# A fused cross-attention and top-2 expert kernel: the residual sum itself is transposed for the router, pair by pair, with router weights centred once

**Profiler page.** The page is one execution under the profiler, slowest core; times in us unless marked ns, Lnnn a source line. Parts: engine busy times, 40 slices in busy tenths (PEclk is TensorE's granted clock), DMA queues, the critical chain, the costliest instruction groups (busy, mean ns, idle before and its releaser), DMA issues.

```text
span 122.7 us, 2538 instructions
## 1 busy us (share of the span) xinstructions
PE 100.7 (82%) x826; PEld 83.7 (68%) x826; DVE 90.8 (74%) x291; ACT 58.6 (48%) x162; POOL 61.7 (50%) x73
## 2 busy tenths in 40 slices
PE   6969999996986599999999999999994999940000
PEld 2334447872452489999999999999994999930000
DVE  5758993849867298899998998889993988641191
ACT  0375193077510385655566666665554455400160
POOL 7560000050009784888887788888887543341050
PEclk9999999999999999999999999999999999997555
DMA  2999999802200111121111121111122200102924
GB/s 66 296 371 421 426 419 412 353 13 94 77 5 21 43 43 45 35 53 35 57 44 48 43 64 43 51 43 43 43 47 44 43 24 21 43 24 47 287 76 124
DMA packets 7023, 13.77 MB, mean 112 GB/s; under 512 B 1153, under 2 KB 4354, under 8 KB 7010
## 3 DMA queue, kind: packets, MB, share of 16 engines
q1 hardware_dynamic: 4560, 9.73, 21.5%
q0 software_dynamic: 1472, 3.02, 9.4%
q10 hardware_dynamic: 978, 0.86, 2.2%
HBM read 11.05 MB, written 2.56 MB: 111 GB/s over the span
## 4 chain that ended last, share of the span: by engine, by line
PE 66%; DMA 14%; DVE 8%; issue 3%; ACT 3%; POOL 3%; DVEq 0%; SPq 0%; ACTq 0%
PE ps L846 16%; PE ps L854 16%; PE ps L842 15%; PE ps L742 7%; DMA results_dram<-y,dst_i 5%; DMA cc<-results_dram 3%; PE ps L789 3%; DMA xg<-tokens_dram,src_i 3%; DMA xs<-x 3%; PE ps L832 2%; PE ps L775 2%; PE ps L776 2%; PE ps L804 2%; POOL rstd L308 2%; PE ps L824 1%
## 5 line engine op out<-in xcount | busy, mean ns | idle before, releaser
L419 ACT ACTIVATE act<-ps,ws 128x128 f32<-128x128 f32 x92 | 33.5, 367 | 23.4 <-PE ps L842 17.6
L707 DVE SCALAR_TENSOR_TENSOR hT<-ps,ws,act 128x128 f32<-128x128 f32 x92 | 31.2, 349 | 9.1 <-ACT act L419 3.7
L846 PE MATMUL ps<-xT,ws 128*128 128x128 f32 x184 | 36.0, 277 | 1.9 <-DVE hT L707 1.9
L842 PE MATMUL ps<-xT,ws 128*128 128x128 f32 x184 | 35.6, 275 | 0.0
L325 POOL DMA_INDIRECT results_dram<-y,dst_i x23 | 26.4, 1146 | 15.5 <-DVE y L697 11.2
L320 POOL DMA_INDIRECT xg<-tokens_dram,src_i x23 | 25.7, 1116 | 15.4 <-DVE src_i L670 8.7
L846 PEld LDWEIGHTS ps<-xT,ws 128*128 128x128 f32 x184 | 27.9, 192 | 2.5 <-DVE hT L707 2.4
L842 PEld LDWEIGHTS ps<-xT,ws 128*128 128x128 f32 x184 | 27.9, 192 | 0.0
L677 DVE COPY ws<-w_all 128x1672 f32 x23 | 24.1, 1050 | 1.0 <-DVE expert_i L673 0.9
L854 PE MATMUL ps<-ws,hT 128*128 128x128 f32 x184 | 24.4, 276 | 0.4 <-DVE y L697 0.4
L854 PEld LDWEIGHTS ps<-ws,hT 128*128 128x128 f32 x184 | 22.4, 192 | 0.6 <-DVE y L697 0.6
(11 more groups left out here) (127 smaller groups left out, 85.9 us busy)
## 6 DMA issues: line engine op xcount, KB each, us to landing
w_all<-wpack SPq DMA_DIRECT2D x8, 836.0 KB, 13.1
cc<-ctxn SPq DMA_DIRECT2D x2, 256.0 KB, 4.9
cc<-ctxT SPq DMA_DIRECT2D x1, 512.0 KB, 6.4
tokens_dram<-xn SPq DMA_DIRECT2D x2, 256.0 KB, 2.0
cc<-results_dram SPq DMA_DIRECT2D x2, 256.0 KB, 4.4
cc<-results_dram ACTq DMA_DIRECT2D x2, 256.0 KB, 4.8
out<-xn SPq DMA_DIRECT2D x4, 128.0 KB, 1.8
xg<-tokens_dram,src_i POOLq DMA_INDIRECT x23, 3.0
```

Of the source, the lines that this page charges most:

```text
L419: sc.activation(act[:, t % 2, c, :], gate_of(FC * t + c), ACT.Gelu, bias=ws[:, t % SLOTS, 2 * F + c:2 * F + c + 1]).then_inc(act_done, 1)
L707: v.scalar_tensor_tensor(out=hT[:, t % 2, c, :], in0=up_of(FC * t + c), scalar=ws[:, t % SLOTS, 2 * F + FC + c:2 * F + FC + c + 1], in1=ac ...
L842: pe.matmul(gate_of(k), ws[:, w, c * P:(c + 1) * P], xT[:, q, :], start=True, stop=True).then_inc(gate_ps, 1)
L846: pe.matmul(up_of(k), ws[:, w, F + c * P:F + (c + 1) * P], xT[:, q, :], start=True, stop=True).then_inc(up_ps, 1)
```

**Old kernel.**

- median of 3 runs: 126.72 us (124.86, 127.02, 126.72)
- profiled execution: its time / its span: 124.47 us / 122.7 us
- busy share of the span: PE 82%, PEld 68%, VectorE 74%, GpSimd 50%, ScalarE 48%
- chain that ended last, by engine: PE 66%, DMA 14%, VectorE 8%, issue 3%, ScalarE 3%, GpSimd 3%
- the same chain, largest lines: L846 16%, L854 16%, L842 15% (expert matmuls), L742 7% (`warm`)
- costs of one: copy PSUM to SBUF 128x256 (L383) 375 ns; `rstd` on GpSimd (L308) 1014 ns

**Computes.**

```python
# channel attention: 4 heads of 32 channels; scores are 32x32 per head, summed over the 128 positions
q  = layernorm(x)
att(w, b) = softmax((q*wq+bq)^T (ctx*wk+bk) * 128**-0.5) applied to (ctx*wv+bv)
x1 = x + 2.0 * (att(global weights) + att(local weights)) * wp + bp
# top-2 routing to 8 experts, on the normed residual sum
xn2   = layernorm(x1)
probs = softmax(xn2 @ router_w.T)            # 8 logits per token
gates = the two largest probs, 0 elsewhere
out   = x1 + sum_e gates[e] * (w2[e] @ (gelu(wg[e] @ xn2 + bg[e]) * (w1[e] @ xn2 + b1[e])) + b2[e])
```

**Modification.** The router weights are centred over the channels once, early (`RWSUM`, `rwc`), so the logits need no subtraction of the mean of each token: the residual sum is copied by ScalarE to SBUF pair by pair (`x1`), the pairs are transposed and multiplied with `rwc`, and VectorE takes its moments from the copy. The order on TensorE goes by pairs of batches. The normed tokens `xn2` are made by ScalarE from `x1` with scale and bias; GpSimd makes the bias (`nmr`). VectorE takes over the copies of the context into `c33` from ScalarE; ScalarE makes `bc` and `vT` earlier, ahead of the exponentials; the factor `2*wp` is applied in the multiplication by the reciprocal sums. The counts and places of `warm` change, and so do PSUM banks. Declarations of semaphores are left out of the diff.

```diff
-        xc = xn
...
+        wp2 = sb("wp2", [D, 1])
+        rwc = sb("rwc", [D, E])
...
         G = [ps[:, g, 0:GB * (HD + 1)].rearrange("p (b j) -> p b j", j=HD + 1) for g in range(GN)]
-        CSUM = [ps[:, 4 + g, 0:GB * HD].rearrange("p (b j) -> p b j", j=HD) for g in range(GN)]
...
-        ATT = [ps[:, 4:6, 0:2 * D].rearrange("p k (b d) -> p k b d", d=D),
-               ps[:, 7, :].rearrange("p (k b d) -> p k b d", k=2, d=D)]
-        ATT_BANKS = ((4, 0, 2), (5, 2, 2), (7, 4, 4))
-        XCT = [ps[:, i, 0:2 * D].rearrange("p (b d) -> p b d", d=D) for i in range(B // 2)]
+        CSUM = [ps[:, 2 + g, 0:GB * HD].rearrange("p (b j) -> p b j", j=HD) for g in range(GN)]
...
+        ATT_BANKS = (4, 5, 2, 3)
+        ATT = [ps[:, n, 0:2 * D].rearrange("p (b d) -> p b d", d=D) for n in ATT_BANKS]
+        XCT = [ps[:, n, 0:2 * D].rearrange("p (b d) -> p b d", d=D) for n in (0, 1, 7, 0)]
+        RWSUM = ps[:, 7, 0:E]
         LOGIT = [ps[:, 6, g * GB * E:(g + 1) * GB * E].rearrange("p (b e) -> p b e", e=E) for g in range(GN)]
...
-            inverse_root(2)
-            inverse_root(3)
+            for g in range(GN):
+                inverse_root(GN + g)
+                pool.wait_ge(mean_done, GN + g + 1)
+                pool.wait_ge(rstd_done, GN + g + 1)
+                gs = slice(g * GB, (g + 1) * GB)
+                pool.tensor_tensor(nmr[:, gs], mean[:, gs], rstd[:, gs], ALU.mult).then_inc(nmr_done, 1)
...
-            for g in range(GN):
-                gs = slice(g * GB, (g + 1) * GB)
-                sc.wait_ge(c_in[g], 16)
-                sc.copy(c33[:, gs, :, 0:HD], cn[:, gs, :].rearrange("p b (h j) -> p b h j", h=H)).then_inc(c33_done, 1)
             sc.wait_ge(small_in, 16)
...
+            def context_sums(g):
+                sc.wait_ge(csum_ps, g + 1)
+                for m in range(2):
+                    sc.mul(bc[:, m, g * GB:(g + 1) * GB], CSUM[g], col[:, 2 + m:3 + m]).then_inc(bc_done, 1)
...
+            context_sums(0)
             for g in range(GN):
...
                                   scale=rstd[:, b:b + 1]).then_inc(xn_act, 1)
-            for g in range(GN):
-                sc.wait_ge(csum_ps, g + 1)
-                for m in range(2):
-                    sc.mul(bc[:, m, g * GB:(g + 1) * GB], CSUM[g], col[:, 2 + m:3 + m]).then_inc(bc_done, 1)
-            for g in range(GN):
-                sc.wait_ge(s_done, g + 1)
-                sc.activation(s[:, g], s[:, g], ACT.Exp, scale=SCALE).then_inc(exp_done, 1)
+            context_sums(1)
             sc.wait_ge(cT_in, 16)
...
                               scale=col[:, 5 + m:6 + m]).then_inc(vT_done, 1)
+            for g in range(GN):
+                sc.wait_ge(s_done, g + 1)
+                sc.activation(s[:, g], s[:, g], ACT.Exp, scale=SCALE).then_inc(exp_done, 1)
             for g in range(GN):
...
                             sT[hs, g].rearrange("p m b d -> p (m b) d")).then_inc(blk_act, 1)
-            for g in range(GN):
-                for i in (2 * g, 2 * g + 1):
-                    sc.wait_ge(xcT_ps, i + 1)
-                    sc.copy(xcT[:, 2 * i:2 * i + 2, :], XCT[i]).then_inc(xcT_sb, 1)
...
-                sc.wait_ge(xc_done, g + 1)
-                sc.copy(pairs_of(x1, g), ATT[g]).then_inc(x1_done, 1)
-            for g in range(GN):
-                sc.wait_ge(rstd_done, GN + g + 1)
...
+            def first_residual(i):
+                sc.wait_ge(att_ps, i + 1)
+                sc.copy(x1[:, 2 * i:2 * i + 2, :], ATT[i]).then_inc(x1_done, 1)
...
+            def transposed_residual(i):
+                sc.wait_ge(xcT_ps, i + 1)
+                sc.copy(xcT[:, 2 * i:2 * i + 2, :], XCT[i]).then_inc(xcT_sb, 1)
...
+            first_residual(0)
+            for i in range(1, 4):
+                first_residual(i)
+                transposed_residual(i - 1)
+            transposed_residual(3)
+            for g in range(GN):
+                sc.wait_ge(nmr_done, GN + g + 1)
                 for b in range(g * GB, (g + 1) * GB):
-                    sc.mul(xn2[:, b, :], xc[:, b, :], rstd[:, b:b + 1]).then_inc(xn2_done, 1)
+                    sc.activation(xn2[:, b, :], x1[:, b, :], ACT.Identity, bias=nmr[:, b:b + 1],
+                                  scale=rstd[:, b:b + 1]).then_inc(xn2_done, 1)
             for g in range(GN):
...
-            def moments(g):
+            def moments(g, of_mean):
...
                 after(k)
-                v.tensor_scalar(part(mean, g), part(mean, g), 0.5, None, ALU.mult).then_inc(mean_done, 1)
...
-            def variances():
-                both(lambda g: v.scalar_tensor_tensor(out=part(half, g), in0=part(half, g), scalar=0.25,
+                v.tensor_scalar(part(mean, g), part(mean, g), of_mean, None, ALU.mult).then_inc(mean_done, 1)
...
+            def variance(g):
+                after(last[g])
+                last[g] = mark(v.scalar_tensor_tensor(out=part(half, g), in0=part(half, g), scalar=0.25,
                                                       in1=part(half, g), op0=ALU.mult, op1=ALU.mult))
-                for g in range(GN):
-                    after(last[g])
-                    v.scalar_tensor_tensor(out=part(var, g), in0=part(var, g), scalar=1.0 / D, in1=part(half, g),
-                                           op0=ALU.mult, op1=ALU.add).then_inc(var_done, 1)
+                after(last[g])
+                v.scalar_tensor_tensor(out=part(var, g), in0=part(var, g), scalar=1.0 / D, in1=part(half, g),
+                                       op0=ALU.mult, op1=ALU.add).then_inc(var_done, 1)
...
             for g in range(GN):
-                moments(g)
-            variances()
+                moments(g, 0.5)
+                variance(g)
...
             v.tensor_scalar(bq_sum[:], col[:, 2:4], float(P), None, ALU.mult).then_inc(factors, 1)
-            for g in range(GN):
+            v.tensor_scalar(wp2[:], col[:, 4:5], 2.0, None, ALU.mult).then_inc(factors, 1)
+            v.wait_ge(rw_ps, 1)
+            v.scalar_tensor_tensor(out=rwc[:], in0=RWSUM, scalar=-1.0 / D, in1=rw, op0=ALU.mult, op1=ALU.add).then_inc(rwc_done, 1)
+            for g in range(GN):
+                gs = slice(g * GB, (g + 1) * GB)
+                v.wait_ge(c_in[g], 16)
+                v.tensor_copy(c33[:, gs, :, 0:HD], cn[:, gs, :].rearrange("p b (h j) -> p b h j", h=H)).then_inc(c33_done, 1)
                 normed(g)
...
-            v.wait_ge(factors, 1)
+            v.wait_ge(factors, 2)
             for g in range(GN):
...
-            both(lambda g: v.tensor_scalar(rsum[:, g], rsum[:, g], col[:, 4:5], 2.0, ALU.mult, ALU.mult))
             for g in range(GN):
                 after(last[g])
-                v.tensor_tensor(flat(s, g), flat(s, g), over(rsum, g), ALU.mult).then_inc(attn_done, 1)
+                v.scalar_tensor_tensor(out=flat(s, g), in0=flat(s, g), scalar=wp2[:], in1=over(rsum, g),
+                                       op0=ALU.mult, op1=ALU.mult).then_inc(attn_done, 1)
             for g in range(GN):
...
             for g in range(GN):
-                for k in range(2):
-                    v.wait_ge(att_ps, (1, 2, 3, 3)[2 * g + k])
+                for i in (2 * g, 2 * g + 1):
+                    v.wait_ge(x1_done, i + 1)
                     for j in range(2):
-                        ins = v.bn_stats(stats[:, g * GB + 2 * k + j, :], ATT[g][:, k, j, :])
+                        ins = v.bn_stats(stats[:, 2 * i + j, :], x1[:, 2 * i + j, :])
                 last[g] = mark(ins)
-                moments(g)
-                v.wait_ge(mean_done, GN + g + 1)
-                v.tensor_tensor(pairs_of(xc, g), ATT[g],
-                                part(mean, g).rearrange("p (k b) -> p k b", k=2).unsqueeze(3).to_broadcast([P, 2, 2, D]),
-                                ALU.subtract).then_inc(xc_done, 1)
-            variances()
+                moments(g, -0.5)
+                variance(g)
             v.wait_ge(consts, N_CONST)
-            v.wait_ge(logit_ps, GN)
+            v.wait_ge(logit_ps, 4)
             for g in range(GN):
...
             pe.wait_ge(ones_bf_done, 1)
-            warm(15, 6)
+            warm(14, 6)
             pe.wait_ge(ones_col, 2)
+            pe.wait_ge(small_in, 16)
+            pe.matmul(RWSUM, ones[:], rw, start=True, stop=True).then_inc(rw_ps, 1)
...
                 pe.wait_ge(x_in[i], 16)
-            for bank, b0, n in reversed(ATT_BANKS):
-                if bank == 5:
-                    warm(4, 6)
-                    pe.wait_ge(bc_done, 4)
-                pe.matmul(ps[:, bank, 0:n * D], ones[0:1, :], bp[:].unsqueeze(1).to_broadcast([1, n, D]), start=True, stop=False)
-                pe.matmul(ps[:, bank, 0:n * D], ident[:], xs[:, b0:b0 + n, :], start=False, stop=False)
-            warm(8, 6)
+            for i in range(4):
+                if i >= 2:
+                    pe.wait_ge(bc_done, 2 * (i - 1))
```

(57 more changed lines are left out.)

**Predicted.** It took attention to first gather as a chain without overlap across stages, then PE-bound expert tiles. Gains of 1.4 before the attention and 1.2 up to the logits, about 2.6 us, gave 123.8 us, 8 in 10 between 121.5 and 125.9.

**After the run.** Change in run time: +1.4%.

| | before | changed |
|---|---|---|
| median of 10 runs each | 126.3 us (124.42 to 129.13) | 126.98 us (126.16 to 128.5) |
| ratio to before, 95% interval | | 1.0143 [1.0089, 1.0197] |
| span of the profiled execution | 122.7 us | 124.1 us |
| first reading of the logits in it | 27.73 | 29.44 |
| from there to the end of the span | 94.97 us | 94.66 us |

The kernel became 1.4% slower, where some 2% faster was forecast. The last two lines say where to look: all of the loss is there when the logits are read.

A forecast was written before the change was run, and what follows sets the result against it.

The forecast's parts named there:

- the clock was held for safe: Ahead of the attention: with fewer warm matmuls, a fall of TensorE to the slower pace (0.40 against 0.22) was held unlikely.
- a gap of TensorE ahead of the scores: Before the attention: TensorE's gap ahead of the scores, estimated at 2.3 us, the reason given for holding the slowdown unlikely.
- the way to end slower: Attention, turns and logits at TensorE's slow pace take about 6 us more, near 130.2 us; slower by over 2%: 0.08.
- about 6.6 us instead of 7.9: Attention to logits: four attention pairs (3.62), logits of two groups (2 x 1.06), four turns of 0.22; saves 1.2 us.
- 2.6 forecast: Up to the first reading of the logits: gain of 1.4 + 1.2, about 2.6 us, expert stage unchanged.
- an attention that begins 1.4 us earlier: Before the attention: fewer warm matmuls and shorter VectorE work let it begin an estimated 1.4 us earlier.
- waits and work of VectorE: Before the attention: VectorE loses its 0.54 wait for `bc` and the 0.35 scaling of `rsum`, but takes on copies into `c33`.
- The rest of the forecast: After the logits: what is gained up to their first reading, at 27.73, moves the end by as much.

**Why the prediction was wrong.**

**The main cause.** In the changed kernel TensorE's granted clock fell from 1.00 to 0.50, from 2.4 to 1.2 GHz, at 12.06 in one profiled execution and at about 11 in a second, and came back at 22.3 in the first. At the low clock the eight steps of sums of `x` and `bp` ahead of the attention took up to 1.15 us each instead of 0.62, and the eight warm matmuls behind them (products whose results nobody reads) 2.94 us, so the attention started at 22.75, though its first inputs were there at about 19.1. With warm matmuls spread over the stretch from 7 to 17, and nothing that computes changed, the clock stayed at 1.00 up to the logits, which were read at 26.79 instead of 29.44, and the time was 0.984 of the kernel before (0.977 to 0.990) where the changed kernel on the same chip was at 1.021 (1.010 to 1.031).

**The step that failed: the clock was held for safe.** The prediction looked for a gap of TensorE ahead of the scores, estimated it at 2.3 us, and took a fall of the clock for unlikely. It named that fall as the way to end slower, at 130.2 us, but in the wrong place: it charged the attention, the transposes and the logits, and these ran at 1.00 (from 22.3 to 29.4). Nor is there such a gap: at 0.62 a step the eight sums alone take 5.0 us, and with the clock kept TensorE was busy in all of the 7.0 us from 13 to 20. The clock fell earlier, in the stretch that begins when the 14 warm matmuls end at 6.3. There TensorE waited 0.37 for the small weights, 0.82 for the first normed batch and 1.38 for ScalarE, and then ran small fp32 products and fp32 sums. The kernel before has the four warm matmuls at 12.24 between larger sums; the changed kernel has none between 6.3 and 19.8. The count alone does not decide: with the old counts put back the clock fell at 11.6, ahead of those four, which ran only at 15.03 behind slow sums, and the time was 131.15 us; the kernel that kept the clock has as many warm matmuls ahead of the attention, 38, at other places. The Trainium skill, page "TensorE: Matmul & The Clock Gate", section "What's actually happening", says that the default state is the throttled one and that activity releases it. The traces agree for the warm matmuls at the start, which first take 0.43 us each and later 0.22; over the fp32 sums the clock stayed at 0.50, with TensorE recorded as busy in all of the 10.15 us from 12.10 to 22.25.

**A step that was missed: ScalarE's table load.** The prediction had no term for it. The diff takes the copies of the context away from ScalarE. With them went the place where its table was loaded: before, at 2.94, while ScalarE had nothing to do; in the changed kernel at 7.49, behind the wait for the first context sums, 1.28 us on the path of `bc` and `xn`. The Trainium skill, page "ScalarE: Activation LUTs", section "Step-by-step: what each stage is for", says that the compiler places the load right before the ACTIVATE that needs it, at about 2.7 us with the drain. This trace agrees on the place and has 1.28 us for the load alone. With the load moved early again, by a copy of one element ahead of all waits for inputs, ScalarE's part of the normed batches began at 8.29 instead of 9.30, but the clock still fell (at 10.4). With the clock kept, loading early moved the logits from 26.79 to 25.70.

**What held.** From the start of the attention to the reading of the logits the prediction had about 6.6 us instead of 7.9. It was 22.75 to 29.44, 6.7 us, in the changed kernel, and 19.01 to 25.70, 6.7 us, with warm matmuls spread and the table loaded early. There the logits are 2.03 us earlier than before (27.73), against 2.6 forecast, and that kernel took 122.07 us against 125.29. The other term of the sum, an attention that begins 1.4 us earlier, came to 0.81 even there (19.01 against 19.82): TensorE ran its sums and the last four warm matmuls until then, and the copies into `blk` started at 17.87, only 0.10 earlier than before, although the prediction had taken waits and work of VectorE out of the chain ahead of them. The rest of the forecast, that what is gained or lost up to the logits moves the end by as much, held between the kernel before and the changed one (94.97 and 94.66 us from the logits to the end); over all profiled executions that stretch took 94.4 to 96.9 us, a spread as large as the gain that was forecast.

**What stays open.** Which of the changes between 6.3 and 12 is enough by itself to let the clock fall was not settled. The early table alone did not hold it, six warm matmuls at one place did not, and the old counts did not. The clock of the kernel before was seen over time in one profile only, where it held. Its mean over a whole execution is on record for 22 others and runs from 0.892 to 0.958, against 0.884 to 0.906 in sixteen of the changed kernel and 0.938 to 0.962 in the ten with warm matmuls spread; so the kernel before probably loses the clock in some executions too, and where is not shown. The second fall of the changed kernel, from about 43 to 46 at the first expert tile, was not followed up; the products there took 0.43 us a pair instead of 0.22.

**What to carry to other kernels.**

When a change moves work around on other engines, read TensorE's instructions as a sequence in time and ask where its waits and its thinly filled products now lie: a clock that falls ahead of the critical stage taxes everything behind it for as long as it stays low, some 10 us here. Place warm matmuls and do not only count them: 38 ahead of the attention lost the clock at the old places and kept it when spread. One that stands behind the slow work comes too late, and takes 0.43 us instead of 0.22. When the first instruction of ScalarE moves, look at where its table load goes, and give it an early instruction that waits for no input.

**What the runs showed of the hardware that was not expected.**

With six warm matmuls at one place only, TensorE's granted clock fell at 15.6 after 3.24 of 3.30 us recorded as busy, with small fp32 products and fp32 sums and no warm matmul; with bf16 warm matmuls spread between the same sums it held at 1.00 (7.90 of 7.90 us busy). So a full PE row on the page is no sign that the clock will hold.

The column of the granted clock reads 1.00 in the first microseconds too, where the warm matmuls follow each other at 0.43 us, the pace of the low clock. Until the first change that it shows, the spacing of equal matmuls is the safer reading.
